# Doubling layer 1's xk by a transfer and a copy instead of a matmul

## The chip, the cores and the metric

The kernel runs on one core of one Trainium2 chip. TensorE (PE) multiplies matrices into PSUM, VectorE (DVE) multiplies and sums elementwise, ScalarE (ACT) applies activations and copies, GpSimd (POOL) issues the gathers and computes elementwise too, and SyncE (SP) issues most transfers, which 16 DMA engines carry out. The metric is the device time of one execution in microseconds (us): 2678.47 us before, the median of three runs (2676.16 to 2678.89).

## The reference

A recommender tower on 2048 samples. Each sample gathers 39 embeddings of 16 numbers. Three layers of a compressed interaction network follow, then a small dense network:

```
e = stack([tbl_f[ids[:, f]] for f in range(39)], axis=1)       # (2048, 39, 16)
x0 = xk = e
for idx, (W, b) in enumerate([(w0, b0), (w1, b1), (w2, b2)]):  # W: (39, fk, 128), fk = 39, 64, 64
    z = relu(einsum('bhd,bkd,hks->bsd', x0, xk, W) + b[None, :, None])
    if idx != 2:
        xk = z[:, :64, :]; direct.append(z[:, 64:, :])
    else:
        direct.append(z)
logit = sum(concatenate(direct, axis=1), axis=-1)              # (2048, 256)
h = relu(concatenate([logit, dense_ctx], axis=1) @ W_top1 + b_top1)   # 272 -> 512
h = relu(h @ W_top2 + b_top2)                                  # 512 -> 256
y = h @ W_top3                                                 # 256 -> 1
```

## The kernel before, in words

The samples are cut into 16 blocks of 128, and each block into 4 tiles (q = 0 to 3) of 4 of the 16 dimensions, so a tile has 512 columns (`COLS`): 4 dimensions of 128 samples. All data is 32 bits wide.

For layers 1 and 2 the pairs (h, k) of 39 fields by 64 rows of xk are laid on the 128 partitions two at a time: partition 2k+j holds row k of xk and one of two fields. That makes 20 chunks of 128 rows. So xk, 64 rows, has to stand on 128 partitions with every row twice. DVE multiplies it, from PSUM, with the field rows broadcast in `x0_bcast`, two chunks (a *group*) at a time, and PE contracts the products with the weights into a bank `z_bank` (layer 0 has 7 chunks of 117 or 78 rows in four groups, from another pairing).

The groups are of three kinds, by the letters of the table `KINDS` (L55: layer 1 is `NGVNGNGVNG`, layer 2 `NGVGNGVGNG`, layer 0 `GVNN`). N: PE multiplies the plain 32-bit product (L838), which shows as two records of each matmul. G and V: the product is split. ACT casts the high part to `product_hi` (L559), POOL (G, L432) or DVE (V, L720) subtracts it to give `product_lo`, and PE does three one-record matmuls in place of the plain one: high by high (L846), high by low weight (L848), low by high (L852). Counted from 0, group 7 of layer 2 is the fourth G and group 9 the fifth.

Every engine runs its own fixed program. The order within a tile is layer 1 of the tile, layer 0 of the *next* tile, layer 2 of the tile, then layer 1 of the next tile. On PE `contract` does a layer. `feed_twice` (L815) is the doubling: a plain 32-bit matmul of the 64 rows of `xk_once` with the 0/1 matrix `twice` (64 by 128) into the PSUM bank `xk[layer]`. It is called twice a tile: for layer 2 after group 0 of the next tile's layer 0, and for layer 1 (of the next tile) after group 2 of layer 2. What it reads is written by ACT's `feed` (L562), the ReLU of 64 rows of `z_bank` into `xk_once`, which lies in the upper half of the tile `two_halves`; `feed` for layer 1 comes in `before_second`, which ACT calls after the cast of group 3 of layer 2 (`EVAC_AFTER`, in `work`, L621 on). DVE starts a layer when `xk_ready[layer]` says so (`dve.wait_ge(xk_ready[1], tile + 1)`).

POOL's program is the subtractions of the G groups with the gathers of a coming block spread between them. SP loads `x0_pair` and `x0_stack` (layer 0's operands) and `x0_bcast` in five pieces a tile, each issued when DVE has multiplied the groups of layer 2 that used the old contents. Once a block, in tile q = 0, PE does the first dense layer, `dense_1` (L857): per 128 outputs three matmuls, of 128, 128 and 16 rows, the last with the context and its weights, which share `two_halves` too.

## Time and profile before

| what | value |
|---|---|
| median of 3 runs | 2678.47 us |
| the profiled execution, its own time | 2680.71 us |
| its span in the profile | 2678.6 us |
| PE busy | 2550.2 us (95%) |
| DVE busy | 2248.3 us (84%) |
| POOL busy | 2131.1 us (80%) |
| ACT busy | 1289.1 us (48%) |
| granted PE clock | 0.996 over the span |
| SP's DMA queue | 461.31 MB, 57.0% of 16 engines |

The span is the profiled part of the execution; 2.1 us lie around it. A busy share is an average over all stages. Below, *record* is one matmul record of the trace. In the timelines the number after "start us" is how long the row's instructions took from the first one's start to the last one's end, and the bracket at the end says how long the engine had been idle and what released it.

### The profile page before, as it was taken

The numbers are of one execution on the slowest core, as the hardware profiler recorded it, in microseconds if no ns is written. First come the engines' busy times: TensorE is split into PE (matmuls) and PEld (weight loads), VectorE is DVE, ScalarE is ACT, GpSimd is POOL, SyncE is SP. The second block draws the span as 40 slices with busy tenths as digits, with TensorE's granted clock in tenths as the row PEclk, the third lists the DMA queues.
The fourth block names the chain that finished last, engine by engine and source line by source line (L and its number), as shares of the span: only waits on it lengthen the run. The fifth ranks groups of instructions, "written<-read, shape, count | busy, mean of one in ns | idle before, by whom it ended". The sixth has DMA issues, their size and how long they took to land. (4 is left out here: it accounts for less than half of the span.)

```text
span 2678.6 us, 32475 instructions
## 1 busy us (share of the span) xinstructions
PE 2550.2 (95%) x8896; PEld 1594.6 (60%) x8896; DVE 2248.3 (84%) x2042; ACT 1289.1 (48%) x1504; POOL 2131.1 (80%) x1300
## 2 busy tenths in 40 slices
PE   0699999999999999999999999999999999999998
PEld 0365666656566565666656566666666656566665
DVE  1589889888888989889898888979889798888985
ACT  1255445545545545445445445545445455445543
POOL 6698787887888888788888888888788888876654
PEclk9999999999999999999999999999999999999998
DMA  4757656566556657656566656657656666656641
GB/s 86 196 163 214 186 152 206 144 192 209 157 182 206 165 163 215 176 160 206 148 192 206 170 172 203 183 150 209 194 149 199 166 186 194 194 158 192 208 133 56
DMA packets 122511, 471.41 MB, mean 176 GB/s; under 512 B 26091, under 2 KB 57966, under 8 KB 82227
## 3 DMA queue, kind: packets, MB, share of 16 engines
q1 hardware_dynamic: 93456, 461.31, 57.0%
q0 software_dynamic: 19968, 5.15, 2.1%
q10 hardware_dynamic: 9059, 4.60, 0.7%
q8 instruction: 13, 0.21, 0.0%
q14 instruction: 15, 0.12, 0.0%
HBM read 463.30 MB, written 7.61 MB: 176 GB/s over the span
## 5 line engine op out<-in xcount | busy, mean ns | idle before, releaser
L432 POOL TENSOR_TENSOR product_lo<-products,product_hi 128x1024 fp32r<-128x1024 f32 (+1 forms) x640 | 1524.1, 2396 | 376.6 <-ACT product_hi L559 371.6
L713 DVE TENSOR_TENSOR products<-xk,x_bcast 128x1024 f32<-128x1024 f32 x1024 | 1210.3, 1214 | 326.5 <-PE xk L818 239.9
L559 ACT CAST product_hi<-products 128x1024 fp32r<-128x1024 f32 (+1 forms) x640 | 669.9, 1049 | 969.4 <-DVE products L713 909.7
L838 PE MATMUL z_bank<-products,w_whole 128*128 128x512 f32 (+2 forms) x2176 | 1015.9, 594 | 2.8 <-DVE products L713 2.8
L846 PE MATMUL z_bank<-product_hi,w_hi 128*128 128x512 f32 (+1 forms) x1920 | 952.5, 496 | 22.8 <-ACT product_hi L559 22.6
L424 POOL DMA_INDIRECT gathered_x<-in_tbl,ids_now x624 | 602.2, 965 | 141.2 <-issue 124.9
L848 PE MATMUL z_bank<-product_hi,w_lo 128*128 128x512 f32 (+1 forms) x1792 | 705.6, 394 | 0.0
L852 PE MATMUL z_bank<-product_lo,w_hi 128*128 128x512 f32 (+1 forms) x1920 | 606.3, 397 | 30.3 <-POOL product_lo L432 30.0
L838 PEld LDWEIGHTS z_bank<-products,w_whole 128*128 128x128 f32 (+2 forms) x2176 | 408.3, 189 | 335.0 <-issue 284.7
L846 PEld LDWEIGHTS z_bank<-product_hi,w_hi 128*128 128x128 f32 (+1 forms) x1920 | 362.0, 189 | 289.5 <-issue 180.5
L852 PEld LDWEIGHTS z_bank<-product_lo,w_hi 128*128 128x128 f32 (+1 forms) x1920 | 354.1, 188 | 143.5 <-POOL product_lo L432 61.9
L848 PEld LDWEIGHTS z_bank<-product_hi,w_lo 128*128 128x128 f32 (+1 forms) x1792 | 338.6, 189 | 156.5 <-issue 105.8
L720 DVE TENSOR_TENSOR product_lo<-split_products,product_hi 128x1024 fp32r<-128x1024 f32 (+1 forms) x320 | 388.0, 1212 | 2.6 <-ACT product_hi L559 2.6
L559 ACT CAST product_hi<-split_products 128x1024 fp32r<-128x1024 f32 (+1 forms) x320 | 325.1, 1016 | 33.3 <-DVE split_products L713 8.6
L713 DVE TENSOR_TENSOR split_products<-xk,x_bcast 128x1024 f32<-128x1024 f32 x256 | 313.1, 1223 | 4.6 <-DMA x_bcast<-x0t_scratch 3.7
L713 DVE TENSOR_TENSOR products<-x_stack_now,x_pair 117x1024 f32<-117x1024 f32 (+1 forms) x192 | 194.1, 1039 | 43.4 <-ACT x_stack_now L551 43.3
L566 ACT ACTIVATE two_halves<-z_bank,bias 64x512 f32<-64x512 f32 x128 | 87.2, 681 | 162.7 <-PE z_bank L852 152.9
L818 PE MATMUL xk<-two_halves 64*128 64x512 f32 x256 | 143.7, 641 | 1.5 <-ACT two_halves L566 1.5
L585 ACT ACTIVATE direct<-z_bank,bias 128x512 f32<-128x512 f32 x64 | 44.0, 688 | 86.5 <-PE z_bank L852 86.4
L812 PE MATMUL side<-ident,gathered_x 128*128 128x128 f32 (+1 forms) x128 | 20.6, 285 | 63.4 <-DMA gathered_x<-in_tbl,ids_now 63.4
L713 DVE TENSOR_TENSOR split_products<-x_stack_now,x_pair 117x1024 f32<-117x1024 f32 x64 | 78.5, 1226 | 0.0
L751 DVE TENSOR_REDUCE tile_sums<-direct 128x128 f32<-128x512 f32 x64 | 66.6, 1041 | 4.2 <-ACT direct L585 4.2
(31 smaller groups left out, 569.0 us busy)
## 6 DMA issues: line engine op xcount, KB each, us to landing
x_bcast<-x0t_scratch SPq DMA_DIRECT2D x256, 1024.0 KB, 11.4
x_pair<-x0t_scratch SPq DMA_DIRECT2D x128, 546.0 KB
x_bcast<-x0t_scratch SPq DMA_DIRECT2D x64, 768.0 KB, 9.5
x_pair<-x0t_scratch SPq DMA_DIRECT2D x64, 468.0 KB
x_bcast<-x0t_scratch SPq DMA_DIRECT2D x64, 256.0 KB, 9.7
x_stack<-x0t_scratch SPq DMA_DIRECT2D x192, 78.0 KB
gathered_x<-in_tbl,ids_now POOLq DMA_INDIRECT x624, 5.1
x0t_scratch<-x0t SPq DMA_DIRECT2D x16, 256.0 KB
```

The source lines that it names most:

```text
L424: pool.indirect_dma_start(gathered_x[:, f * DIM:(f + 1) * DIM], None, tables[f][:, :], bass.IndirectOffsetOnAxis(ids_now[:, f:f + 1], 0))\
L432: nc.gpsimd.tensor_tensor(product_lo[0:r, at, 0:group.n, :], product_of(i, group, group.c, group.n), product_hi[0:r, at, 0:group.n, :].bit ...
L559: nc.scalar.copy(product_hi[0:r, at, 0:group.n, :], product_of(i, group, group.c, group.n))\
L566: nc.scalar.activation(xk_once, z_of(q)[0:HALF, :], ACT.Relu, bias=bias[layer][0:HALF, :]).then_inc(xk_once_ready[layer + 1], 1)
L713: last = nc.vector.tensor_tensor(product_of(i, group, c, n), a.unsqueeze(1).broadcast_to([r, n, COLS]), b, ALU.mult)
L720: nc.vector.tensor_tensor(product_lo[0:r, at, 0:group.n, :], product_of(i, group, group.c, group.n), product_hi[0:r, at, 0:group.n, :].bit ...
L751: nc.vector.tensor_reduce(tile_sums_2[:, q, :], direct_2[:, :].rearrange("p (d b) -> p b d", b=P), AX.X, ALU.add).then_inc(summed_2, 1)
L818: nc.tensor.matmul(xk[layer][:, :], twice, xk_once, start=True, stop=True).then_inc(xk_ready[layer], 1)
L838: last = nc.tensor.matmul(z_now, w_whole[0:r, place[which, c], :], product_of(i, group, c, 1)[:, 0, :], start=(c == 0), stop=(ends and c = ...
L846: nc.tensor.matmul(z_now, w_hi[0:r, at, :], hi, start=(c == 0), stop=False)
L848: nc.tensor.matmul(z_now, w_lo[0:r, at, :], hi, start=False, stop=False)
L852: last = nc.tensor.matmul(z_now, w_hi[0:r, at, :], product_lo[0:r, part_slot(i, group), c - group.c, :], start=False, stop=(ends and c == ...
```

## The change

Layer 1's xk is no longer doubled by PE. After `feed`, ACT issues a transfer (`copy_out`) that reads the 64 rows of `xk_once` twice into `xk_twice`, 128 partitions of SBUF, and after the cast of group 6 of layer 2 (`COPIED_AFTER`) it waits for the transfer and copies `xk_twice` to the PSUM bank `xk[1]` (`copy_in`). Layer 2's doubling stays on PE, with `xk_once` and `twice` on all 128 partitions (the added 64 rows are zero). The context and its weights are on 128 partitions too, with zeros below row 16, so `two_halves` is replaced by five tiles. POOL writes the zeros once, at the start. The room that gathers have for their descriptors in SBUF is set to 4096 bytes of a partition, where nothing was set before.

```diff
+COPIED_AFTER = 6
-        two_halves = sb("two_halves", [P, COLS + P])
-        xk_once, twice = two_halves[HALF:P, 0:COLS], two_halves[HALF:P, COLS:]
-        wt1_ctx, context_now = two_halves[0:CONTEXT, 0:HID1], two_halves[0:CONTEXT, COLS:]
+        xk_once = sb("xk_once", [P, COLS])
+        twice = sb("twice", [P, P])
+        xk_twice = sb("xk_twice", [P, COLS])
+        wt1_ctx = sb("wt1_ctx", [P, HID1])
+        context_now = sb("context_now", [P, P])
...
+            nc.gpsimd.memset(xk_once[0:HALF, :], 0.0)
+            nc.gpsimd.memset(wt1_ctx[:, :], 0.0)
+            nc.gpsimd.memset(context_now[:, :], 0.0).then_inc(zeroed, 1)
...
+            act.wait_ge(zeroed, 1)
             act.dma_start(wt1_10[HALF:P, :], t["W_top1"][0:HALF, :]).then_inc(mlp_w_loaded, 16)
...
+            def copy_out(layer, tile):
+
+                act.wait_ge(xk_once_ready[layer], tile + 1)
+                if not (isinstance(tile, int) and tile == 0):
+                    act.wait_ge(xk_ready[layer], tile)
+                act.dma_start(xk_twice[:, :], xk_once[HALF:P, :].unsqueeze(1).broadcast_to([HALF, 2, COLS]))\
+                    .then_inc(xk_twice_loaded[layer], 16)
+
+            def copy_in(layer, tile):
+
+                act.wait_ge(xk_twice_loaded[layer], 16 * (tile + 1))
+                nc.scalar.copy(xk[layer][:, :], xk_twice[:, :]).then_inc(xk_ready[layer], 1)
...
             feed(0, 1, START_GROUPS)
+            copy_out(1, 0)
             direct_0(0, 0, z_of(1))
+            copy_in(1, 0)
...
                             feed(0, q + 1, number(i, next_zeroth[-1]) + 1)
+                            copy_out(1, tile + 1)
...
+                            if next_zeroth and group is second_layer[COPIED_AFTER]:
+                                copy_in(1, tile + 1)
...
-                nc.tensor.matmul(xk[layer][:, :], twice, xk_once, start=True, stop=True).then_inc(xk_ready[layer], 1)
+                nc.tensor.matmul(xk[layer][:, :], twice[:, :], xk_once[:, :], start=True, stop=True)\
+                    .then_inc(xk_ready[layer], 1)
...
-                         (wt1_ctx, context_now)]
+                         (wt1_ctx[:, :], context_now[:, :])]
...
-                    if next_zeroth:
-                        contract(i, second_layer, tile, q, 2, 1, tile + 1)
-                    else:
-                        contract(i, second_layer, tile, q)
+                    contract(i, second_layer, tile, q)
...
-    nc = bacc.Bacc("TRN2", target_bir_lowering=False, num_devices=1)
+    nc = bacc.Bacc("TRN2", target_bir_lowering=False, num_devices=1, dynamic_dma_scratch_size=4096)
```

On PE, in layer 2 of a tile with q = 1, before (the three L852 and L846 rows are those of groups 2 and 3; `xk` is layer 1's bank):

```order
L852 MATMUL z_bank<-product_lo,w_hi 128x512 [waits lo_ready_vector]
L852 MATMUL z_bank<-product_lo,w_hi 128x512
L818 MATMUL xk<-two_halves 128x512 [waits xk1_once_ready]
L846 MATMUL z_bank<-product_hi,w_hi 128x512 [waits hi_ready]
L848 MATMUL z_bank<-product_hi,w_lo 128x512
```

and the same place now:

```order
L883 MATMUL z_bank<-product_lo,w_hi 128x512 [waits lo_ready_vector]
L883 MATMUL z_bank<-product_lo,w_hi 128x512
L877 MATMUL z_bank<-product_hi,w_hi 128x512 [waits hi_ready]
L879 MATMUL z_bank<-product_hi,w_lo 128x512
L877 MATMUL z_bank<-product_hi,w_hi 128x512
```

The doubling is gone from between group 2 and group 3.

On ACT, from the cast of group 3 of layer 2 to those of groups 5, 6 and 7, in the same tile, before (L540 is the transposed embeddings of the next block, in this tile alone; the row with x3 is groups 7 and 9 of layer 2 and group 1 of layer 1):

```order
L559 CAST product_hi<-products 128x1024 [waits product_used,product_ready]
L566 ACTIVATE two_halves<-z_bank,bias 64x512 [waits product_used]
L573 ACTIVATE direct<-z_bank,bias 64x512 [waits summed_10]
L540 COPY x0t<-side 128x512 [waits x0t_stored,turned]
L559 CAST product_hi<-products 128x1024 [waits product_used,product_ready]
L559 CAST product_hi<-split_products 128x1024 [waits product_used,product_ready]
L559 CAST product_hi<-products 128x1024 [waits product_used,product_ready] x3
```

and now:

```order
L571 CAST product_hi<-products 128x1024 [waits product_used,product_ready]
L578 ACTIVATE xk_once<-z_bank,bias 64x512 [waits product_used]
L586 DMA xk_twice<-xk_once 128x1x512 [waits xk1_ready,xk1_once_ready]
L598 ACTIVATE direct<-z_bank,bias 64x512 [waits summed_10]
L552 COPY x0t<-side 128x512 [waits x0t_stored,turned]
L571 CAST product_hi<-products 128x1024 [waits product_used,product_ready]
L571 CAST product_hi<-split_products 128x1024 [waits product_used,product_ready]
L592 COPY xk<-xk_twice 128x512 [waits xk1_twice_loaded]
L571 CAST product_hi<-products 128x1024 [waits product_used,product_ready] x3
```

The transfer is issued right behind the ReLU, and the copy with its wait stands ahead of the cast of group 7.

## Rows read from the trace of the kernel before

**Rows 1.** Busy time of each engine in four tiles, q = 0 to 3.

```profile
1243.21:1287.29 44.08, 44.08 (x171) 28.61 (x171) 34.61 (x31) 20.85 (x28) 34.61 (x22) 1.00 0.66 182
1287.29:1325.59 38.30, 38.30 (x135) 24.22 (x135) 34.31 (x32) 20.52 (x23) 32.57 (x21) 1.00 0.53 166
1325.59:1365.17 39.58, 38.43 (x127) 22.99 (x127) 34.63 (x31) 19.39 (x21) 32.10 (x20) 1.00 0.67 192
1365.17:1403.33 38.16, 37.65 (x127) 23.32 (x127) 36.52 (x34) 19.36 (x21) 33.54 (x22) 1.00 0.65 189
```

**Rows 2.** Timeline of DVE, POOL and PE where tile q = 3 ends.

```profile
1394.58 2.09 DVE L761 TENSOR_REDUCE logit<-tile_sums 128x128 f32<-128x512 f32 x2
...
1398.96 2.40 POOL L432 TENSOR_TENSOR product_lo<-products,product_hi 117x1024 fp32r<-117x1024 f32 x1 [1.27 <-ACT product_hi L559]
...
1401.41 0.73 PE L852 MATMUL z_bank<-product_lo,w_hi 117*128 117x512 f32 x2 [0.52 <-POOL product_lo L432]
```

**Rows 3.** Timeline of PE around two doublings' neighbours, tile q = 2.

```profile
1326.88 4.46 PE L838 MATMUL z_bank<-products,w_whole 117*128 117x512 f32 x10
...
1333.47 0.61 PE L852 MATMUL z_bank<-product_lo,w_hi 128*128 128x512 f32 x2
1334.02 1.12 PE L818 MATMUL xk<-two_halves 64*128 64x512 f32 x2
1335.07 0.50 PE L846 MATMUL z_bank<-product_hi,w_hi 128*128 128x512 f32 x1
```

**Rows 4.** The chain of waits: the first and second dense layer of one block.

```profile
2526.88 4.02 PE side L867 x24
...
2546.92 1.78 PE side L875 x16
```

**Rows 5.** Timeline of ACT in tile q = 2 (its copy L551, q = 1, first).

```profile
1306.30 0.60 ACT L551 COPY x_stack_now<-x_stack 117x512 f32<-117x512 f32 x1
...
1331.31 0.68 ACT L566 ACTIVATE two_halves<-z_bank,bias 64x512 f32<-64x512 f32 x1
...
1335.89 1.05 ACT L559 CAST product_hi<-products 128x1024 fp32r<-128x1024 f32 x1
```

**Rows 6.** Timeline of POOL in tile q = 2.

```profile
1334.98 4.75 POOL L432 TENSOR_TENSOR product_lo<-products,product_hi 128x1024 fp32r<-128x1024 f32 x2
1339.89 0.96 POOL L424 DMA_INDIRECT gathered_x<-in_tbl,ids_now  x1 [0.16 <-issue]
1340.87 2.39 POOL L432 TENSOR_TENSOR product_lo<-products,product_hi 128x1024 fp32r<-128x1024 f32 x1
...
1346.64 2.38 POOL L432 TENSOR_TENSOR product_lo<-products,product_hi 128x1024 fp32r<-128x1024 f32 x1 [3.38 <-ACT product_hi L559]
```

**Rows 7.** Timeline of PE: group 7's low parts, q = 0, 1, 2, 2 (group 9), 3.

```profile
1263.79 0.62 PE L852 MATMUL z_bank<-product_lo,w_hi 128*128 128x512 f32 x2
...
1304.13 0.62 PE L852 MATMUL z_bank<-product_lo,w_hi 128*128 128x512 f32 x2
...
1341.94 0.62 PE L852 MATMUL z_bank<-product_lo,w_hi 128*128 128x512 f32 x2
...
1344.81 0.40 PE L852 MATMUL z_bank<-product_lo,w_hi 128*128 128x512 f32 x1
...
1381.53 0.61 PE L852 MATMUL z_bank<-product_lo,w_hi 128*128 128x512 f32 x2
```

**Rows 8.** The view of DMA issues: KB each, median us to landing.

```profile
w_hi<-w_lo ACTq DMA_DIRECT2D x2, 32.0 KB, 1.8
```

**Rows 9.** The gathers, by tile: all; one issued at 1249.24; one at 1295.69.

```profile
DMA to landing us min/median/max: 2.2/5.1/11.4
...
DMA to landing us min/median/max: 8.1/8.1/8.1
...
DMA to landing us min/median/max: 5.2/5.2/5.2
```

**Rows 10.** Timeline of DVE at its first multiplication of layer 1.

```profile
96.11 2.35 DVE L713 TENSOR_TENSOR products<-xk,x_bcast 128x1024 f32<-128x1024 f32 x2 [7.83 <-PE xk L818]
```

More of the change, by code:

```diff
@@ L302, in build @@
         gathered = [sem("gathered_early"), sem("gathered_late"), sem("gathered_last")]
+        zeroed = sem("zeroed")
         turned = sem("turned")
@@ L320, in build @@
         twice_loaded = sem("twice_loaded")
+        xk_twice_loaded = [None, sem("xk1_twice_loaded")]
         summed_10 = sem("summed_10")
@@ L334, in _ @@
             sp.dma_start(ident[:], t["ident"]).then_inc(ident_loaded, 16)
-            sp.dma_start(twice, t["twice"]).then_inc(twice_loaded, 16)
+            sp.dma_start(twice[:], t["twice"]).then_inc(twice_loaded, 16)
             def store_x0t(i, pairs_used=None):
@@ L395, in loads @@
                             sp.wait_ge(h1_ready, i)
-                        sp.dma_start(context_now, t["context_t"][i, :, :]).then_inc(context_loaded, 16)
+                        else:
+                            sp.wait_ge(zeroed, 1)
+                        sp.dma_start(context_now[0:CONTEXT, :], t["context_t"][i, :, :]).then_inc(context_loaded, 16)
                     if last and q == TILES - 1:
@@ L506, in _ @@
             act.dma_start(wt1_2[:], t["W_top1"][P:2 * P, :]).then_inc(mlp_w_loaded, 16)
-            act.dma_start(wt1_ctx, t["W_top1"][2 * P:, :]).then_inc(mlp_w_loaded, 16)
+            act.dma_start(wt1_ctx[0:CONTEXT, :], t["W_top1"][2 * P:, :]).then_inc(mlp_w_loaded, 16)
             act.dma_start(wt2[:], t["W_top2"].rearrange("(c p) n -> p c n", p=P)).then_inc(mlp_w_loaded, 16)
@@ L565, in feed @@
                 act.wait_ge(product_used, contracted)
-                nc.scalar.activation(xk_once, z_of(q)[0:HALF, :], ACT.Relu,
+                nc.scalar.activation(xk_once[HALF:P, :], z_of(q)[0:HALF, :], ACT.Relu,
                                      bias=bias[layer][0:HALF, :]).then_inc(xk_once_ready[layer + 1], 1)
+            def copy_out(layer, tile):
[7 more added lines that the diff above has]
+                nc.scalar.copy(xk[layer][:, :], xk_twice[:, :]).then_inc(xk_ready[layer], 1)
             def direct_0(i, q, z_now):
@@ L891, in _ @@
             pe.wait_ge(twice_loaded, 16)
+            pe.wait_ge(zeroed, 1)
             contract(None, START[0], 0, 1)
-            feed_twice(1, 0)
             def work(i, first=False, last=False):
@@ L944 @@
     give("ident", np.eye(P, dtype=np.float32))
-    give("twice", np.repeat(np.eye(HALF, dtype=np.float32), 2, axis=1))
+    give("twice", np.repeat(np.eye(P, HALF, -HALF, dtype=np.float32), 2, axis=1))
     give("context_t", np.asarray(inputs["dense_ctx"]).reshape(BLOCKS, P, CONTEXT).transpose(0, 2, 1))
```

## The prediction

> **What bounds the kernel now.** I read the busy times by tile first, then the timelines of the engines around the doublings, then the transfers. In the tiles q = 0 and q = 1 PE is busy for all of the 44.08 and 38.30 us [rows 1]: there every us taken from PE counts. In q = 2 it is busy 38.43 of 39.58 us and in q = 3 37.65 of 38.16, so something else is already late there. In q = 3 it is DVE: it works 36.52 of 38.16 us, has the 2.09 us of logit sums ahead of layer 0, and the chain cast, POOL's subtraction, PE follows it; PE waited 0.52 us for POOL just ahead of layer 2's doubling, which opens the next tile on DVE [rows 1, 2]. In q = 2 DVE and POOL run late in layer 1: POOL stood still for 3.38 us before its first subtraction there [rows 6]. So the same cut on PE is worth its full price in two tiles of four and next to nothing in the other two. All times below are counted from T, the moment when DVE starts layer 2, the left edge of each row of [rows 1].
>
> **What PE loses.** Two L852 records start 0.23 apart (0.62 for two, 0.40 for one [rows 7]), so after the pair at 1333.47 the next record could start at 1333.93. It starts at 1335.07, behind the doubling, and lasts 0.50 where such a one takes 0.40 [rows 3, 7]: the doubling costs 1.14 + 0.10 = 1.24 us. A plain matmul on full rows costs at most 0.89 (ten records, two of which make one, in 4.46 us [rows 3]), so 0.35 of the 1.24 is what the 64-row form costs. Removed: 64 x 1.24 = 79 us. Padded, and rid of 0.35 each: 64 x 0.35 = 22 us. The first dense layer takes 4.02 us for 24 records; the second takes 1.78 for 16, all of full rows, 0.111 each [rows 4]. At that rate 24 take 2.67, so padding the 16-row matmuls saves 1.35 us a block, 22 us. Together 123 us of PE. More multiplied rows cost nothing in columns, and a loss from padding would have to be larger than these gains; I see no row for one and put its bound at 0.
>
> **What ACT gains, and the path it makes.** The copy is 128x512 from SBUF to PSUM, like the 0.60 us one of x0_stack [rows 5]; 0.2 to 0.3 us go for the issue and its wait. ACT is busy about half of each tile [rows 1], so the work alone is hidden. But the copy stands ahead of group 7's cast and waits for the transfer, and behind it on ACT stand the casts of groups 7 and 9 and then all of layer 1; POOL waits for these and PE for POOL. DVE needs xk[1] itself only after layer 2, at about T + 14.6.
>
> In q = 2 the ReLU ends at 1331.99, so the transfer is issued by about T + 6.6 [rows 5]. From its landing to the end of POOL's subtraction of group 7 it is copy 0.60, cast 1.05, subtraction 2.38 and some 0.3 of handovers: 4.3 us [rows 5, 6]. PE takes that low part at 1341.94 [rows 7]. With the doubling gone it would take it 1.24 earlier, and 0.2 earlier still against T, since part of the padding's gain lies behind the doubling that starts DVE: at 1340.5, T + 14.9. So the landing may be no later than T + 10.6, 4.0 us after the issue.
>
> **How long the transfer takes** no row shows. Alone, the nearest is the transfer of 32 KB from SBUF to SBUF on ACT's queue, 1.8 us [rows 8]; this one writes 256 KB, and 224 KB more at the mean rate in a tile (192 GB/s at a share of 0.67 [rows 1], 287 at a full one) are 0.8: 2.5 us. But it is issued among SP's loads of x0_pair and x0_bcast. Gathers, one small packet for each engine, landed 2.2 us after issue at best, 5.1 in the median, 11.4 at worst; one issued 6.0 us after T in q = 0 took 8.1, one issued 8.4 after T in q = 1 took 5.2 [rows 9]. Adding what they lost (5.9 and 3.0) to 2.5 gives 8.4 us in q = 0 and 5.5 in q = 1. In q = 2, where the pair loads come later, I take 8.0, in q = 3 the middle, 7.0. The ends for all are 1.8 and 11.4.
>
> The Trainium skill (DMA: Bandwidth & Descriptors, section Anatomy of one DMA) gives 2.0 us plus the bytes at 436 GB/s for a transfer issued by GpSimd, as an estimate 2.6 us here; the alone-value of this trace agrees, the gathers under load do not, and by the page the second rival's time would come out.
>
> **The sum, by tile.**
> - q = 2: landing T + 14.6, group 7's low part 4.3 later at T + 18.9, PE late by 4.0. Then POOL has a gather (1.14 us with its gap) and group 9's 2.39 before PE's next need 2.87 later [rows 6, 7]: 0.6 more, 4.6. PE ends layer 2 4.6 - 1.44 = 3.2 later than before. Its idle 1.15 of this tile takes up part; POOL comes to layer 1 at 1348.0 instead of 1346.64, 1.4 late. Between 2.0 and 1.4 I take 1.6, less 0.2 for the padded doubling: +1.4.
> - q = 3: landing T + 13.6, low part T + 17.9; PE wants it at 1381.53 - 1.44 = T + 14.9 [rows 7]. Late 3.0 + 0.6, less 1.44, less the 0.5 it waited before, less 0.2: +1.5.
> - q = 1: landing T + 12.1, low part T + 16.4; PE at 1304.13 - 1.44 = T + 15.4: 1.0 + 0.6, less 1.44 and 0.2: 0.
> - q = 0: landing T + 15.0, low part T + 19.3. The dense layer lies before, PE wants it at 1263.79 - 1.44 - 1.35 = T + 17.8 [rows 7]. Late 1.5, against 2.8 + 0.2 saved: -1.5.
>
> +1.4 a block, 16 blocks: +22 us. At the start DVE waited for the doubling until 96.11 [rows 10]; the transfer, with x0_bcast's first loads under way, takes its place: +6 (1 to 10). Costed at nothing: POOL's three zeroings lie ahead of the gathers while ids are on their way, and ACT's wait for them ahead of loads that are needed blocks later; if not covered, 1 to 3 us once. The smaller room for gather descriptors: no row shows how many are held. If a gather had to wait for the one before, the 39 at the start would go at 2.2 us or more; I take 0 and leave it in the slow tail. The 256 KB more a tile, 0.9 us of the transfers at the rate above, push x0_bcast later, where DVE has slack in three tiles; 0 to 0.5 us a tile, 0 taken.
>
> The profiled execution took 2680.71 us: 2680.7 + 22 + 6 = 2708.7. It was 2.2 above the median, so I predict 2706 us.
>
> **Rivals.** A us of the landing is worth about 16 x 4 = 64 us, so the cases differ by it.
> - *Faster, the landing 1 us sooner* than I add up: 2706 - 64 = 2642. For it: the gathers' delay may hold in part for POOL's own issue. Against: the two rows are in place.
> - *Faster, the wait hidden*, the other side's limit: landing by T + 10.6 or sooner, so an issue to landing of 4 us at most. Then q = 0 gains 3.0, q = 1 1.6, and q = 2 and q = 3, bound by DVE and POOL, only 0.2 each: 5.0 x 16 = 80, less 2 at the start: 2678.5 - 78 = 2600. It decides from 4.0 us on; only a queue of ACT's that passes SP's loads would give it.
> - *All PE time counts*: 2678.5 - 123 = 2555. Against it stand the idle of PE in q = 2 and 3 and DVE's 36.52 of 38.16.
> - *Slower still*: the 8 rows that each engine writes alternate with 8 KB packets of x0_bcast. At 287 GB/s over 16 engines one is 0.46 us, eight 3.6: 2706 + 230 = 2936. The Trainium skill (same page, Queues, rings and completion order) says that an engine drains a whole packet of some 9 to 17 descriptors before it goes to another queue; by that the 8 go in one turn and this rival falls away. No row shows it.
> - *Even*: the landing 0.4 us sooner than mine.
>
> **How the numbers follow.** Forecast, 2690 to 2780: 0.44. Even, within 0.2% (about 5 us, what a measurement can tell from none): 0.09. 1 us sooner, 2615 to 2672: 0.22. Hidden, about 2600: 0.15. All PE: 0.02. Above 2790, alternating or a gather stall: 0.08. Faster 0.39, same 0.09, slower 0.52. The range 2605 to 2790 leaves out the last two and part of the hidden one; the forecast's own is 2690 to 2780.
>
> **What would show it.** Issue to landing of xk_twice: 5.5 to 8.4 us, shortest in q = 1. ACT idle before the copy, released by that transfer, 2 to 5 us a tile. PE waiting at group 7's and 9's low parts of layer 2. L867 x24 near 2.7 us, the remaining doubling 0.9. Tile lengths near 42.6, 38.3, 41.0, 39.7. Wrong if the transfer lands within 4 us, or if PE's idle appears in layer 1 rather than in layer 2.

## The result, and the profile after

The changed kernel takes 2810.28 us (median of 4 runs, 2809.02 to 2818.47), against 2677.31 us (4 runs, 2674.14 to 2678.89) for the kernel before, run beside it: ratio 1.0505, 95% interval 1.0482 to 1.0528. The prediction was 2706 with a range of 2605 to 2790: the sign is right, the size is not, and the time lies 20 us above the range.

Lines of the page after the change: span, busy time of each engine, the queue that carries the transfer, and the loads of x0_bcast with their median landing (11.4 us before):

```profile
span 2807.4 us, 32441 instructions
...
PE 2503.7 (89%) x8768; PEld 1607.4 (57%) x8768; DVE 2242.6 (80%) x2042; ACT 1311.0 (47%) x1568; POOL 2130.3 (76%) x1303
...
q10 hardware_dynamic: 18275, 21.38, 2.8%
...
x_bcast<-x0t_scratch SPq DMA_DIRECT2D x256, 1024.0 KB, 9.0
```

The chain of waits, summed by line:

```profile
by line: POOL product_lo L439 23.1%; issue 20.0%; PE z_bank L869 11.7%; POOL gathered_x L431 10.8%; DMA xk_twice<-xk_once 8.6%; PE z_bank L883 6.0%; PE z_bank L877 4.6%; PE z_bank L879 4.1%; DVE products L743 2.9%; ACT product_hi L571 1.7%;
```

PE's busy time fell from 2550.2 to 2503.7 us and its share from 95% to 89%: it does less and waits more. POOL's work is the same as before (2131.1), yet POOL holds a third of this chain, and the transfer itself 9%. (In the profile before, the chain could be followed for only 5% of the span, so it gives no share to compare with.)

The view of the tile `xk_twice`, whole run:

```profile
L586 ACTq DMA_DIRECT2D xk_twice<-xk_once x64: 530/531/603, 94.6 to 2745.4; - x64
L592 ACT COPY xk<-xk_twice x64: 589/591/592, 107.4 to 2750.0; 128x512 f32<-128x512 f32 x64
...
  DMA xk_twice<-xk_once: 310.9, 64
...
  DVE products L743: 123.6, 36
...
DMA to landing us min/median/max: 4.6/8.8/13.0
```

ACT stood idle 310.9 us, 4.9 a tile, for this transfer ahead of the copy (over blocks 2 to 14 it is 5.0, 2.1, 8.4 and 3.6 in q = 0 to 3); the forecast was 2 to 5. The landing takes 4.6 to 13.0 us from the issue, where 5.5 to 8.4 was forecast.

Busy time by tile (us and for each engine busy time; then PE's granted clock, the share of the DMA engines and GB/s), q = 0 to 3, to be held against [rows 1]:

```profile
1313.21:1358.67 45.46, 43.00 (x170) 28.62 (x169) 34.48 (x31) 21.37 (x29) 34.62 (x22) 0.96 0.62 178
1358.67:1397.48 38.81, 37.41 (x134) 23.91 (x133) 34.34 (x31) 20.86 (x24) 31.30 (x20) 1.00 0.53 171
1397.48:1442.13 44.65, 38.05 (x126) 24.21 (x125) 34.37 (x31) 19.57 (x22) 33.43 (x21) 0.92 0.69 190
1442.13:1484.47 42.34, 39.10 (x126) 24.64 (x125) 36.48 (x33) 19.58 (x22) 34.53 (x23) 0.92 0.55 170
```

Over blocks 2 to 14 the four tiles last on average:

| tile | before | forecast | after | after - forecast |
|---|---|---|---|---|
| q = 0 | 44.2 | 42.6 | 43.9 | +1.3 |
| q = 1 | 38.3 | 38.3 | 38.7 | +0.4 |
| q = 2 | 39.5 | 41.0 | 45.0 | +4.0 |
| q = 3 | 38.2 | 39.7 | 40.7 | +1.0 |

The block is 8.1 us longer than before, times 16 is 129 us, and the start lasts 6 us more; that makes 135, against the 133 us of the result. The forecast had +1.4 a block. Four of the missing 6.7 us are in q = 2, so that tile comes first.

ACT, PE, POOL and DVE in this q = 2, which starts at T = 1397.48 (timeline; the bracket is the idle time before the row and what ended it):

```profile
1403.22 0.68 ACT L578 ACTIVATE xk_once<-z_bank,bias 64x512 f32<-64x512 f32 x1
1403.93 0.53 ACTq L586 DMA_DIRECT2D xk_twice<-xk_once  x1
...
1416.20 0.59 ACT L592 COPY xk<-xk_twice 128x512 f32<-128x512 f32 x1 [8.51 <-DMA xk_twice<-xk_once]
1416.73 1.99 ACT L571 CAST product_hi<-products 128x1024 fp32r<-128x1024 f32 x2
...
1417.01 2.35 DVE L743 TENSOR_TENSOR products<-xk,x_bcast 128x1024 f32<-128x1024 f32 x2 [4.91 <-ACT xk L592]
...
1417.82 0.79 PE L877 MATMUL z_bank<-product_hi,w_hi 128*128 128x512 f32 x1 [6.21 <-ACT product_hi L571]
1418.41 0.63 PE L879 MATMUL z_bank<-product_hi,w_lo 128*128 128x512 f32 x1
1418.84 0.63 PE L877 MATMUL z_bank<-product_hi,w_hi 128*128 128x512 f32 x1
...
1417.85 2.39 POOL L439 TENSOR_TENSOR product_lo<-products,product_hi 128x1024 fp32r<-128x1024 f32 x1 [8.58 <-ACT product_hi L571]
1420.38 0.97 POOL L431 DMA_INDIRECT gathered_x<-in_tbl,ids_now  x1
1421.37 4.71 POOL L439 TENSOR_TENSOR product_lo<-products,product_hi 128x1024 fp32r<-128x1024 f32 x2
...
1435.55 4.73 POOL L439 TENSOR_TENSOR product_lo<-products,product_hi 128x1024 fp32r<-128x1024 f32 x2
...
1440.55 0.61 PE L883 MATMUL z_bank<-product_lo,w_hi 117*128 117x512 f32 x2
1441.00 1.02 PE L848 MATMUL xk<-xk_once,twice 128*128 128x512 f32 x2
...
1442.15 1.22 DVE L743 TENSOR_TENSOR products<-xk,x_bcast 128x1024 f32<-128x1024 f32 x1 [5.38 <-PE xk L848]
```

Three things are to be seen. The transfer is issued at T + 6.4, as forecast, but its copy starts at T + 18.7. The other three engines stop behind it: DVE for 4.91 us, PE for 6.21, POOL for 8.58. And from 1417.85 on POOL does not stop again: seven subtractions and five gathers run end to end to 1440.28, PE takes the last low part 0.27 us later, does layer 2's doubling at 1441.00, and DVE begins the next tile at 1442.15. So this tile ends 26 us after the copy starts, and POOL's work alone sets that to within a few tenths of a us; PE, which has no idle time there either, follows right behind it. Before, POOL had 3.38 us of idle time at the start of layer 1 in this tile [rows 6].

The fourth thing is PE's pace behind the stall. The records at 1418.41 and 1418.84 are 0.43 apart; in [rows 7] the pitch was 0.23. The clock, by the same windows view over the stall and behind it:

```profile
1411.60:1417.80 6.20, 0.02 (x1) 0.00 (x0) 1.29 (x2) 1.59 (x3) 0.00 (x0) 0.81 1.01 361
...
1418.40:1421.80 3.40, 3.00 (x7) 1.82 (x6) 3.40 (x4) 2.62 (x4) 3.24 (x3) 0.50 1.01 420
...
1424.00:1442.00 18.00, 18.00 (x64) 11.78 (x63) 12.77 (x12) 7.97 (x9) 16.70 (x11) 1.00 0.34 79
```

While PE stood still the granted clock fell to its lower level, 1.2 of 2.4 GHz (0.81 is the mean of a window that lies partly at either level), and it stayed there for PE's first 4.5 us of work, to 1422.3. Between the start and the last tile there are 31 such stretches in the run, 191 us together; PE works 146 us in them, of which some 68 us are lost by the longer pitch (an estimate: 0.20 of every 0.43 us). Before there was one, of 3.4 us. This was in no step of the prediction.

### The profile page after: what moved, and what is told of

It is laid out like the page before. It is cut to its first block, busy times and chain, and to the rows that moved or that the text cites. A ratio compares the mean times of both kernels' runs of the same rounds, so it can differ in the third digit from the quotient of the medians.

```text
span 2807.4 us, 32441 instructions
## 1 busy us (share of the span) xinstructions
PE 2503.7 (89%) x8768; PEld 1607.4 (57%) x8768; DVE 2242.6 (80%) x2042; ACT 1311.0 (47%) x1568; POOL 2130.3 (76%) x1303
## 4 chain that ended last, share of the span: by engine, by line
POOL 34%; PE 29%; issue 20%; DMA 9%; DVE 4%; ACT 3%; ACTq 0%; POOLq 0%; DVEq 0%
POOL product_lo L439 23%; PE z_bank L869 12%; POOL gathered_x L431 11%; DMA xk_twice<-xk_once 9%; PE z_bank L883 6%; PE z_bank L877 5%; PE z_bank L879 4%; DVE products L743 3%; ACT product_hi L571 2%; DVE split_products L743 1%; PE xk L848 1%; ACT xk_once L578 1%; PE side L898 1%; ACT hid L617 0%; PE side L842 0%
## 5 line engine op out<-in xcount | busy, mean ns | idle before, releaser
L877 PE MATMUL z_bank<-product_hi,w_hi 128*128 128x512 f32 (+1 forms) x1920 | 986.2, 514 | 144.9 <-ACT product_hi L571 144.7
L869 PE MATMUL z_bank<-products,w_whole 128*128 128x512 f32 (+2 forms) x2176 | 1051.5, 611 | 17.0 <-DVE products L743 17.0
L571 ACT CAST product_hi<-products 128x1024 fp32r<-128x1024 f32 (+1 forms) x640 | 660.3, 1047 | 580.1 <-DVE products L743 565.9
L879 PE MATMUL z_bank<-product_hi,w_lo 128*128 128x512 f32 (+1 forms) x1792 | 714.4, 399 | 0.0
L883 PE MATMUL z_bank<-product_lo,w_hi 128*128 128x512 f32 (+1 forms) x1920 | 621.9, 406 | 69.9 <-POOL product_lo L439 69.8
L869 PEld LDWEIGHTS z_bank<-products,w_whole 128*128 128x128 f32 (+2 forms) x2176 | 423.7, 197 | 366.5 <-issue 313.3
L877 PEld LDWEIGHTS z_bank<-product_hi,w_hi 128*128 128x128 f32 (+1 forms) x1920 | 368.4, 192 | 354.9 <-ACT product_hi L571 157.6
L578 ACT ACTIVATE xk_once<-z_bank,bias 64x512 f32<-64x512 f32 x128 | 87.4, 683 | 273.5 <-PE z_bank L883 264.1
L592 ACT COPY xk<-xk_twice 128x512 f32<-128x512 f32 x64 | 37.8, 590 | 310.9 <-DMA xk_twice<-xk_once 310.9
```

The costliest lines, as they stand in the source:

```text
L571: nc.scalar.copy(product_hi[0:r, at, 0:group.n, :], product_of(i, group, group.c, group.n))\
L578: nc.scalar.activation(xk_once[HALF:P, :], z_of(q)[0:HALF, :], ACT.Relu, bias=bias[layer][0:HALF, :]).then_inc(xk_once_ready[layer + 1], 1)
L869: last = nc.tensor.matmul(z_now, w_whole[0:r, place[which, c], :], product_of(i, group, c, 1)[:, 0, :], start=(c == 0), stop=(ends and c = ...
L877: nc.tensor.matmul(z_now, w_hi[0:r, at, :], hi, start=(c == 0), stop=False)
L879: nc.tensor.matmul(z_now, w_lo[0:r, at, :], hi, start=False, stop=False)
L883: last = nc.tensor.matmul(z_now, w_hi[0:r, at, :], product_lo[0:r, part_slot(i, group), c - group.c, :], start=False, stop=(ends and c == ...
```

## What the transfer waits for

The view of the transfers, cut at the moment when the first of the transfer's 128 packets (2 KB each, on queue q10) begins to move: for each queue packets, MB and share of the 16 engines. First q = 1 (issue 1365.13, first packet 1368.13, last 1370.29), then q = 2 (1403.93, 1410.67, 1415.35).

```profile
DMA packets 170, 1.26 MB, mean 418 GB/s; under 512 B 16, under 2 KB 16, under 8 KB 16
...
q1 hardware_dynamic: 170, 1.26, 100.4%
...
DMA packets 205, 0.64 MB, mean 296 GB/s; under 512 B 31, under 2 KB 31, under 8 KB 159
...
q1 hardware_dynamic: 62, 0.38, 58.8%
q10 hardware_dynamic: 143, 0.26, 46.1%
...
DMA packets 262, 1.31 MB, mean 194 GB/s; under 512 B 68, under 2 KB 88, under 8 KB 161
...
q1 hardware_dynamic: 236, 1.31, 98.4%
...
DMA packets 346, 1.38 MB, mean 295 GB/s; under 512 B 56, under 2 KB 79, under 8 KB 212
...
q1 hardware_dynamic: 173, 1.11, 76.6%
q10 hardware_dynamic: 141, 0.26, 21.0%
```

In q = 2 nothing of the transfer moves for 6.8 us after the issue, in which SP's queue q1 holds the engines for 98.4% of the time. Then its rows take 4.7 us, with 346 - 212 = 134 packets of 8 KB or more among them. In q = 1 the wait is 3.0 us, and the rows take 2.2 with 205 - 159 = 46 large packets among them. Means over blocks 2 to 14, in us from the issue:

| tile | first packet | last packet | copy starts | T + |
|---|---|---|---|---|
| q = 0 | 4.6 | 8.5 | 9.3 | 15.8 |
| q = 1 | 3.2 | 5.2 | 6.0 | 12.4 |
| q = 2 | 6.6 | 11.3 | 12.2 | 18.6 |
| q = 3 | 3.6 | 6.5 | 7.3 | 13.7 |

The landing that the view of the tile `xk_twice` reports comes some 0.8 us behind the last packet, and the copy starts within 0.04 us of it. So about half of each landing is the wait ahead of the first packet. q = 2 is the tile in which SP issues the six loads of x0_pair and x0_stack and the context right ahead of x0_bcast, in the 4 us behind T; the engines are still on these when the transfer is issued.

The Trainium skill (DMA: Bandwidth & Descriptors, section Queues, rings and completion order) has an engine finish a whole packet of some 9 to 17 descriptors before it goes to another queue. The prediction used that rule against the fourth rival alone, and did not apply it to the wait: 9 to 17 rows of 8 KB at the 0.31 us that one such row lasts in the trace would be 2.8 to 5.3 us before the transfer's turn comes, an estimate from that page, against 3.2 to 6.6 measured, of which some 1.3 pass even where SP holds its loads back (a run below). By the same rule all of an engine's eight rows would then go in one turn. The counts (134 large packets beside 141 small ones in q = 2) show that both queues moved through the stretch, but the trace does not tell the engines apart, and engines that take their turns one after the other would give such counts as well. No run here settles which it is.

## The experiments

Each ratio is to the kernel before on the same chip, with its 95% interval; tile lengths are means over blocks 2 to 14.

**Padding alone.** Both doublings stay on PE; no transfer, no copy; the rest of the change as it is.

```diff
-            copy_out(1, 0)
...
-            copy_in(1, 0)
...
-                            copy_out(1, tile + 1)
...
-                            if next_zeroth and group is second_layer[COPIED_AFTER]:
-                                copy_in(1, tile + 1)
...
+            feed_twice(1, 0)
...
-                    contract(i, second_layer, tile, q)
+                    if next_zeroth:
+                        contract(i, second_layer, tile, q, 2, 1, tile + 1)
+                    else:
+                        contract(i, second_layer, tile, q)
```

> Both doublings on PE, everything else as in the changed kernel (128 rows, zeroed tiles, the small room for gather descriptors), no transfer and no copy. Theory A (the loss is the wait of ACT for the transfer, and PE's clock that falls after each stall): no stall, clock 0.99 or more, and the padding gives 0.35 us at each doubling and 1.35 us a block at the first dense layer, whole in q = 0 and 1 and little in q = 2 and 3: 2620 to 2655 us. Rival B (the small descriptor room or the zeroed tiles cost something): not under 2677 us.

Measured 2628.15 us, 0.9809 (0.9793 to 0.9825); tiles 41.9, 37.5, 39.9, 38.1. The padding gives 49 us, nearly all in q = 0 and q = 1, and POOL's zeroings and the smaller room for descriptors cost nothing that shows (q = 2 alone is longer, by 0.3). This is the best kernel of the study that computes everything, 1.9% faster than the kernel before. Its busy time by tile:

```profile
1226.67:1268.42 41.75, 41.75 (x172) 28.37 (x171) 34.59 (x31) 21.02 (x28) 34.62 (x22) 1.00 0.70 193
1268.42:1305.93 37.51, 37.51 (x136) 24.54 (x135) 34.33 (x31) 20.54 (x23) 32.07 (x20) 1.00 0.55 170
```

Against [rows 1] these two tiles are still all PE, and shorter by 2.3 and 0.8 us.

**The transfer goes on, but the copy does not wait for it.**

```diff
-                act.wait_ge(xk_twice_loaded[layer], 16 * (tile + 1))
-                nc.scalar.copy(xk[layer][:, :], xk_twice[:, :]).then_inc(xk_ready[layer], 1)
+                nc.scalar.copy(xk[layer][:, :], xk_once[:, :]).then_inc(xk_ready[layer], 1)
...
+                if landed is not None:
+                    act.wait_ge(xk_twice_loaded[1], 16 * landed)
```

(`landed` is the wait of the next `feed`, half a tile later, so that `xk_once` is not overwritten while it is read.)

> The transfer is issued as in the changed kernel, but the copy into xk[1] reads xk_once instead of xk_twice and does not wait for it (layer 1 then multiplies undoubled rows, so that part of the result is left out); the transfer's landing is waited for only where xk_once is written next. Theory A: ACT idle before the copy is gone, PE stalls little, clock 0.98 or more, about 2600 us. Rival B (the transfer's 256 KB a tile slow down the loads of x0_bcast and with them everything): 2700 us or more, with DVE waiting for x0_bcast.

Measured 2641.87 us, 0.9863 (0.9846 to 0.9879); tiles 41.0, 36.7, 40.6, 39.5. The wait is worth 2810 - 2642 = 168 us. The 42 us over the expected 2600 asked for the next run.

**The same without the transfer.**

```diff
-                act.dma_start(xk_twice[:, :], xk_once[HALF:P, :].unsqueeze(1).broadcast_to([HALF, 2, COLS]))\
-                    .then_inc(xk_twice_loaded[layer], 16)
```

> As the run without the wait, but the transfer is not issued at all; the copy reads xk_once (layer 1 multiplies undoubled rows, that part of the result is left out). Theory E (the 14 us by which the run without the wait is slower than padding alone, in q = 2 and 3, are x0_bcast pushed back by the transfer's 256 KB): 2595 to 2615 us, DVE waiting for x0_bcast some 40 us as before. Rival F (they are ACT's: copy, issue and the later casts): stays at 2635 to 2645.

Measured 2604.04 us, 0.9723 (0.9701 to 0.9744); tiles 41.0, 36.6, 39.7, 38.2. The difference, 38 us, is the traffic: q = 2 and q = 3 are 0.9 and 1.3 us longer with it. Who waits for the loads of x0_bcast, with the transfer and without it:

```profile
  DVE products L744: 68.1, 45
...
  DVE split_products L744: 24.5, 40
```

```profile
  DVE products L740: 49.8, 25
...
  DVE split_products L740: 5.8, 20
```

That is 92.6 against 55.6 us of waiting by DVE: 37 us. The last pieces of x0_bcast arrive later, as the median landing of 12.7 against 11.6 us also says.

**PE kept at work through its stall**, to see what the clock is worth: matmuls with zero weights are added ahead of group 7 (0 to 6, by tile) and ahead of its low part (1).

```diff
+FILL_HI = (1, 0, 6, 1)
+FILL_LO = (1, 1, 1, 1)
...
+                def fill(n):
+                    for _ in range(n):
+                        nc.tensor.matmul(z_now, zero_w[:, :], w_whole[:, 3:7, :].rearrange("p c n -> p (c n)"),
+                                         start=False, stop=False)
```

> The changed kernel, with matmuls by zero weights put into PE's wait at group 7 of layer 2 (before its high part 1, 0, 6, 1 of them in q = 0 to 3, before its low part 1 each, 0.86 us apiece); they add zero and wait for nothing. The wait for the transfer stays. Theory A: the half clock after the stalls (mean granted clock 0.962) is due to PE standing still; with PE kept at work the clock is 0.985 or more and the time falls to 2710 to 2750 us. Rival C (the clock is not what costs, the stall alone is): 2800 us or more, since nothing that PE waits for comes sooner.

Measured 2801.77 us, 1.0455 (1.0438 to 1.0473), granted clock 0.996 over the span, no stretch at the lower level between the start and the last tile; tiles 43.3, 38.8, 44.5, 40.9. Only 8 us come back, as the rival said. One tile q = 2 of it, POOL's first and last subtractions in it, and the low part that PE makes of the last:

```profile
1387.08:1431.63 44.55, 42.77 (x140) 25.66 (x139) 34.40 (x32) 19.75 (x22) 33.32 (x21) 1.00 0.69 190
```

```profile
1407.41 2.38 POOL L442 TENSOR_TENSOR product_lo<-products,product_hi 128x1024 fp32r<-128x1024 f32 x1 [8.56 <-ACT product_hi L575]
...
1425.10 4.73 POOL L442 TENSOR_TENSOR product_lo<-products,product_hi 128x1024 fp32r<-128x1024 f32 x2
...
1429.89 0.73 PE L897 MATMUL z_bank<-product_lo,w_hi 117*128 117x512 f32 x2
```

PE runs at full clock, and the tile is hardly shorter: PE takes the last low part at 1429.89, right behind POOL's end at 1429.83. From POOL's first subtraction to the end of the tile it is 24.2 us here, and 1442.13 - 1417.85 = 24.3 in the changed kernel. On average over blocks 2 to 14 the clock is worth a little more than this tile shows. From the copy's start to the end of the tile it is now 27.5, 26.3, 25.8 and 26.2 us in q = 0 to 3, against 28.1, 26.3, 26.4 and 26.9: some 2 us a block, or 32 in all. Two things take most of it away again: the copy in q = 3 starts 0.9 us later (T + 14.6), and the last stretch of the run, where PE has nothing to wait for, is 8.6 us longer by the added matmuls. So the lower clock is real, but it costs about half of the 68 us that the stretched records suggest, and the wait costs far more.

**The copy behind group 9's cast**, so that nothing of layer 2 stands behind the wait.

```diff
-COPIED_AFTER = 6
+COPIED_AFTER = 9
```

> COPIED_AFTER = 9: the copy with its wait stands behind the cast of group 9, so no cast of layer 2 waits for the transfer; DVE gets xk[1] at landing + 0.7 instead of T + 14.6. Theory A (what costs is the start of POOL's chain of subtractions and gathers, which behind group 7 runs without idle to the next tile's start; the landing sets it): POOL idle at group 7 is gone, the landing now delays DVE only, by 0 to 4 us: 2640 to 2700 us. Rival D (the late xk[1] matters as much as the late cast, the chain only starts one step later): 2760 us or more.

Measured 2709.01 us, 1.0116 (1.0098 to 1.0135), 9 above the expected range and far below the rival's; tiles 41.1, 38.5, 41.2, 41.2. Of the 168 us 101 are gone. What is left is the landing itself, against DVE's start of layer 1:

```profile
  DVE products L743: 181.6, 51
  ACT xk L592: 160.3, 63
```

Now DVE is the first to wait, 181.6 us. No place of the copy can mend that.

**The copy behind group 7's cast.** The same line, with 7.

> The changed kernel with the copy behind the cast of group 7 in all tiles: of layer 2 only group 9 is left behind the wait. Theory H: POOL's chain from the landing loses one subtraction (2.4 us) and a gather or so (1.1), so it is landing plus 23.7 instead of 27.1; in q = 2 that is 17.8 + 23.7 = 41.5 us, in q = 0, 1 and 3 it falls under what these tiles take with all copies behind group 9 (41.1, 38.5, 41.2). Four tiles sum to about 162, so 2700 to 2730 us, near the 2709 of that kernel. Rival J (each cast behind the wait costs the same share): half way between 2709 and 2810, about 2760.

Measured 2723.23 us, 1.0167 (1.0150 to 1.0184), in the expected 2700 to 2730; the rival's 2760 falls. The tiles are 42.0, 38.1, 42.8, 39.8. In q = 2 the copy starts at T + 18.6 as in the changed kernel and the tile ends 24.2 us later instead of 26.4: one subtraction less behind the wait. (One cast less stands behind it too, so this run and the one before do not by themselves tell POOL's chain from PE's; the filled run does.)

**The copy late in q = 2 alone.**

```diff
-COPIED_AFTER = 6
+COPIED_AFTER_IN = (6, 6, 9, 6)
...
-                            if next_zeroth and group is second_layer[COPIED_AFTER]:
+                            if next_zeroth and group is second_layer[COPIED_AFTER_IN[q]]:
```

> The changed kernel with the copy (and its wait for the transfer) behind the cast of group 9 in tiles q = 2 alone; in q = 0, 1 and 3 it stays behind group 6. Theory H (in q = 2 the tile's length is the landing plus POOL's rest of the tile, so what is put ahead of the wait there comes off that tile and is not given back elsewhere): q = 2 falls from 45.0 us to about 41.2, as in the kernel with all copies behind group 9, the other three stay within 0.5 of 43.9, 38.7 and 40.7, and the whole comes to 2810 - 16 x 3.8 = 2749 us, between 2730 and 2765. Rival I (DVE and POOL take the work left over into q = 3, which is bound by DVE): q = 3 grows by most of what q = 2 loses, and the whole stays above 2785.

Measured 2790.02 us, 1.0420 (1.0402 to 1.0437); tiles 43.0, 38.8, 41.4, 43.8. In q = 2 the theory's 41.2 came out, and the total went the rival's way: q = 3 took 3.1 of the 3.6 us. But not for the rival's reason, since DVE's work is the same. ACT and POOL in one such q = 3 (T = 1425.75):

```profile
1442.61 0.59 ACT L592 COPY xk<-xk_twice 128x512 f32<-128x512 f32 x1 [6.65 <-DMA xk_twice<-xk_once]
...
1444.25 2.39 POOL L439 TENSOR_TENSOR product_lo<-products,product_hi 128x1024 fp32r<-128x1024 f32 x1 [6.71 <-ACT product_hi L571]
```

On average the copy starts at T + 16.7, where it was T + 13.7: the first packet moves 5.6 us after the issue in place of 3.6. SP issued this tile's six pair loads at T - 3.0 to T - 0.8; in the changed kernel, with a longer q = 2, at T - 6.3 to T - 4.1. The DMA engines' backlog does not shrink with the tile, so a shorter tile only brings the next transfer closer to the loads ahead of it. Both theories missed this.

**SP holds x0_bcast back until the transfer has landed.**

```diff
+                        if k == 0:
+                            sp.wait_ge(xk_twice_loaded[1], 16 * (TILES * i + q + 2))
```

> The changed kernel, but SP holds all x0_bcast pieces of the next tile until the transfer has landed. Theory A (the landing is late because SP's packets stand before and between those of the transfer): without x0_bcast the landing is 2.5 to 4 us after the issue in q = 1 and up to 7 where pair loads are still running (q = 0, 2, 3), median near 5 instead of 8.8, ACT idles less before the copy; but x0_bcast starts 6 us later and DVE waits for it: 2750 to 2900 us in all. Rival (the transfer itself is slow, reading each row twice from 64 partitions): the landing stays over 8 us.

Measured 2716.38 us, 1.0149 (1.0126 to 1.0171); tiles 41.0, 37.3, 42.8, 41.0.

```profile
  DMA xk_twice<-xk_once: 131.7, 50
...
DMA to landing us min/median/max: 3.0/5.2/12.4
```

The first packet now moves 1.2 to 1.4 us after the issue in all four tiles, against 3.2 to 6.6, and the landing in q = 0, 1 and 3 falls to 5.1, 3.6 and 5.2 us. So the transfer waits for work that SP's queue had put on the engines. The range expected for the total was too high, since DVE's wait for x0_bcast is only 134.7 + 8.8 us. In q = 2 the first packet says little: 24 of the 128 rows move in the first 3 us, the next one 5.6 us after the issue, and the last 8.3 us after it. The copy there starts at T + 15.4. With x0_bcast held back, the loads that SP issued ahead of the transfer in this tile are the six pair loads and the context, so it is these that most of the rows wait for.

**No doubling at all**: ACT writes both halves of the PSUM bank, and every piece of x0_bcast comes in two transfers of 64 partitions, with one field to each half.

```diff
-                sp.dma_start(pairs, source(i, first, q, [[0, HALF], [PIECE * COLS, 2], [1, n * COLS]]))\
-                    .then_inc(bcast_loaded[k], 16)
+                for j in range(2):
+                    sp.dma_start(pairs[j * HALF:(j + 1) * HALF, :],
+                                 source(i, first + j * PIECE, q, [[0, HALF], [1, n * COLS]]))\
+                        .then_inc(bcast_loaded[k], 16)
```

> No doubling by PE or by a transfer in either layer: the two halves of the partitions hold the same 64 rows of xk (partition 64 j + k for 2 k + j, weights and x0_bcast laid out to match, each x0_bcast piece in two transfers), and ACT writes the ReLU of z_bank straight into both halves of the PSUM bank, two ACTIVATEs of 0.68 us. PE loses 2 x 1.24 us a tile and 1.35 us a block. Theory A: no new wait, PE 181 us less busy, most of it gained where PE bounds, and DVE no longer waits for PE's doubling: 2500 to 2580 us at full clock. Rival: DVE and POOL bound (DVE works 36.5 of 38.2 us in q = 3), so no more than the 78 us of the case in which the wait is hidden: 2600 us; or twice as many loads on SP's queue delay x0_bcast: over 2650.

Measured 3238.24 us, 1.2087 (1.2067 to 1.2107). The second rival had the direction, over 2650, but nothing forecast the size. The view of the transfers:

```profile
q1 hardware_dynamic: 98496, 461.30, 70.9%
...
x_bcast<-x0t_scratch SPq DMA_DIRECT2D x512, 512.0 KB, 20.2
```

The same 461.3 MB now take 70.9% of a longer span, where they took 57.0% before. A packet of 8 KB lasts 612 ns in the median, before 313. The next run puts the upper halves on ACT's queue.

```diff
-                for j in range(2):
+                for j in range(2 if both else 1):
...
+            def load_upper(i, q, k):
...
+                act.dma_start(x0_bcast[HALF:P, k * PIECE:k * PIECE + n, :].rearrange("p c n -> p (c n)"),
+                              bass.AP(at.tensor, at.offset, [[0, HALF], [1, n * COLS]]))\
+                    .then_inc(bcast_loaded[k], 16)
```

> As the run with ACT writing both halves of xk, but the pieces for the lower 64 partitions are issued by SP and those for the upper 64 by ACT, so that both halves can be written at the same time. Theory G (a packet into one half of the partitions takes 612 ns where one of a 128-partition load takes 313, because only half of the ways into SBUF are used; two queues whose packets alternate use all): packets near 320 ns again, DVE no longer waiting for x0_bcast, 2500 to 2600 us. Rival (the rate is lost by the form of the transfer, whichever queue): packets stay near 600 ns and the time over 3100 us.

Measured 3183.32 us, 1.1878 (1.1843 to 1.1913), a packet 544 ns in the median. Two queues do not bring the rate back, so it goes with the form of the transfer. Whether the half of the partitions or the 64 reads of one row of DRAM is the reason stays open.

## Why the prediction was right or wrong

The ladder of the runs: before 2677; padded 2628 (-49); layer 1's doubling off PE 2604 (-24); the transfer's traffic 2642 (+38); the wait for it 2810 (+168).

- **What PE loses.** Right. By the prediction's rows padding saves 0.35 us a doubling and 1.35 us a first dense layer. The padded kernel pads two doublings a tile, so 0.7 + 1.35 = 2.05 us in q = 0 and 0.7 in q = 1, where PE sets the length; measured 2.3 and 0.8. The remaining doubling costs 0.86 us (records from 1441.00 to 1442.09, less 0.23), where 0.9 was said; the dense layer's 24 records take 2.7.
- **The hidden case.** Its 2600 was right for a kernel in which the transfer costs nobody anything: 2604 without the transfer. With the transfer on its way and not waited for it is 2642.
- **The start.** +6 forecast, +6 measured (DVE's first tile start is 129.9, before 124.0).
- **The landing in q = 0, 1 and 3.** About right: measured T + 15.8, 12.4 and 13.7, forecast T + 15.0, 12.1 and 13.6.
- **The landing in q = 2: the step that failed.** Taken as 8.0 us from the issue, T + 14.6; measured 12.1, T + 18.6, so 4.0 us later. The prediction said "In q = 2, where the pair loads come later, I take 8.0", a value near q = 0's from a gather [rows 9], though the same sentence named the traffic that makes this tile the worst. Even the end kept for the range, 11.4, is short of the mean there. With the 0.8, 0.3 and 0.1 us of the other tiles the landings make 5.2 of the 6.7 us a block.
- **What the landing pushes.** Nearly right. By the forecast the tile ends 27.6, 26.2, 26.4 and 26.1 us behind the landing in q = 0 to 3; measured 28.1, 26.3, 26.4 and 26.9. The steps that lead there count how late the low parts reach PE, and PE's time to spare; in the trace it is POOL, with seven subtractions and five gathers and no pause, that sets the length in q = 2, and PE waits ahead of group 7's high part (6.21 us) more than at the low parts. The two ways of counting come out alike.
- **PE's lower clock: the term that was missing.** With PE filled these four are 27.5, 26.3, 25.8 and 26.2, so the clock costs 0.6, 0, 0.7 and 0.7 us, of which some 1.5 a block lie above the forecast. That q = 2 came out to the tenth is luck: the forecast was 0.6 too long there without the clock, and the clock fills it.
- **A slip in the sum.** q = 1, 2 and 3 carry 0.6 us for group 9, q = 0 does not. With it the block comes to +2.0 and the total to about 2716, still in the range and still 94 below the result. And the 0.89 us of a full-row doubling was read from rows of 117, not 128; the measured 0.86 shows that this did no harm.
- **The traffic, taken as 0.** In this kernel right by accident: DVE waits for x0_bcast 4.2 us in all, since the tiles are long. As a price it is wrong: 38 us as soon as the tiles are short.
- **A us of the landing is worth 16 x 4 = 64 us.** Right between the runs and the tiles: q = 2 landed 4.0 us late and lasted 4.0 longer than forecast, and in the run with the copy late in q = 2 alone, q = 3's copy started 3.0 later and the tile took 3.1 more. From block to block it holds less well: in the changed kernel the length of the tile grows by 1.0 us for each us of the copy's start in q = 1, but by 1.8 in q = 3 (correlation 0.97 in both).
- **The rivals.** The first two need earlier landings in every tile; not so. The fourth (2936) had the right ingredient, a transfer that shares the engines with SP's packets, at the wrong place: ahead of the first packet 1.9 to 5.3 us pass beyond the 1.3 of the run in which SP held back. The forecast had this wait only as what two gathers lost, which fits q = 0, 1 and 3 and not q = 2.

Summed: 1.4 + 5.2 (landings) + 1.5 (clock) = 8.1 a block, times 16, plus 6, on 2677 is 2813, against 2810.

## What to carry to other kernels

Price a transfer on a critical path by what its engines are given in the few us ahead of its issue, tile by tile, and not by its bytes or by a median landing; where another queue keeps them at 98%, several us pass before its first row moves, and a shorter tile only makes that worse. A wait placed in an engine's fixed program is charged with everything that stands behind it up to the next start, on the engine that has the most work left (here POOL, with PE close behind), not only on the one that was busiest before. The plain half of an edit can be worth more alone: the padding without the transfer gave 1.9%.

## What the runs showed of the hardware

- A transfer of 256 KB within SBUF landed 3.0 us after its issue at best (with SP's loads held back) and 13.0 at worst (in the changed kernel, 8.8 in the median). Its first packet moved 1.3 us after the issue when SP held its loads back, and 3.2 to 6.6 us after it when SP did not.
- When PE stood idle for 6.2 us its granted clock went from 1.00 to 0.50, and the first 4.5 us of work behind it ran at 0.43 us a record where 0.23 is usual. Keeping PE at work was worth 2 us a block, not the 4 of the stretched records.
- 64 transfers of 256 KB that nobody waits for cost 38 us, 37 of them as DVE's waits for the loads that share the engines.
- Loads that broadcast one DRAM row to 64 partitions in two transfers move an 8 KB packet in 612 ns (544 on two queues), against 313 ns for the one transfer to 128 partitions with two rows alternating.
- Matmuls on 64 or 16 rows among full ones cost more than the same padded with zeros: 0.35 us for each doubling and 1.35 us for 24 small records by the prediction's rows, and 49 us in all by the run.
